# Triangle layers with TensorE's dense work in three pieces, an earlier probability scaling, and more product buffers

## The diff under test

- TensorE's dense work, which stood in six places between the units, stands in three: {W1 of the step before, output projection}, {W2, pair transposes, probability transposes} after unit 5, {hn transposes, v1} after unit 13. The addition of h to the W2 result becomes a transpose that opens the accumulation.
- VectorE's product buffers go from 2 to 5, GpSimd's from 2 to 3.
- VectorE scales the probabilities after product 3 instead of product 5; ScalarE copies the transposed probabilities ahead of the root of the norms.
- The root and VectorE's reciprocal become exp(-0.5 ln(var + eps)) on ScalarE, with one activation table set loaded before the steps.
- The last norm: in the first layer VectorE multiplies by out_g from PSUM and GpSimd adds out_b one step later; in the last layer both are left to the convolution layer, where ScalarE's copies into the image take them as scale and bias.
- In the global layer the norms run four groups ahead instead of three, with moments behind VectorE's key subtraction and the centring ahead of the q copies.

```diff
+D_BUFFERS, P_BUFFERS = 5, 3
...
-                units = ORDINAL[engine]
-                if k >= 2:
-                    return after(n, NU, units[k - 2] + 1)
-                return after(n - 1, NU, units[len(units) + k - 2] + 1)
+                units, buffers = ORDINAL[engine], {"D": D_BUFFERS, "P": P_BUFFERS}[engine]
+                if k >= buffers:
+                    return after(n, NU, units[k - buffers] + 1)
+                return after(n - 1, NU, units[len(units) + k - buffers] + 1)
...
-                        if units:
-                            unit(n, 0)
-                            unit(n, 1)
                         if dense:
                             pe.wait_ge(s["o_copy"], after(prv))
                             pe.wait_ge(s["hT_copy"], after(prv - 1))
@@ -589,32 +589,25 @@
                                                       start=(k == 0), stop=(k == REGIONS - 1))
                             mm.then_inc(s["wo_mm"], 1)
                         if units:
-                            for u in range(2, 6):
+                            for u in range(0, 6):
                                 unit(n, u)
                         if last:
 
                             pe.wait_ge(s["relu_ready"], after(old))
-                            pe.wait_ge(s["on_ready"], after(old - 1))
+                            pe.wait_ge(s["scaled"] if scaled else s["on_ready"], after(old - 1))
+                            for k in range(KC):
+                                nc.tensor.matmul(psum[:, X, k * P:k * P + P], hT[:, k * P:k * P + P], eye, is_transpose=True,
+                                                 start=(k == 0), stop=False, skip_group_check=True)
                             for f in range(FC):
-                                nc.tensor.matmul(psum[:, X, 0:E], reluT[:, f * P:f * P + P], w2[:, f, :],
-                                                 start=(f == 0), stop=False, skip_group_check=True)
-                            for k in range(KC):
-                                mm = nc.tensor.matmul(psum[:, X, k * P:k * P + P], hT[:, k * P:k * P + P], eye,
-                                                      start=False, stop=(k == KC - 1), skip_group_check=True)
+                                mm = nc.tensor.matmul(psum[:, X, 0:E], reluT[:, f * P:f * P + P], w2[:, f, :],
+                                                      start=False, stop=(f == FC - 1), skip_group_check=True)
                             mm.then_inc(s["w2_mm"], 1)
-                        if units:
-                            for u in range(6, 9):
-                                unit(n, u)
                         if prep:
                             pe.wait_ge(s["pair_in"], slot_after_each(nxt))
                             pe.wait_ge(s["v1_high"], after(nxt - 1))
                             for k in range(KC):
                                 mm = nc.tensor.transpose(psum[:, V, k * P:k * P + P], x_pair[:, k * P:k * P + P], eye)
                             mm.then_inc(s["pairT_mm"], 1)
-                        if units:
-                            unit(n, 9)
-                            unit(n, 10)
-                        if prep:
                             pe.wait_ge(s["probs_ready"], after(nxt))
                             a_bank = psum[:, T, :].rearrange("p (h j) -> p h j", j=N)
                             for row in range(2):
@@ -626,20 +619,21 @@
                                                              probs[:, block:block + P], eye)
                             mm.then_inc(s["a_mm"], 1)
                         if units:
-                            unit(n, 11)
+                            for u in range(6, 14):
+                                unit(n, u)
+                        if dense:
+                            pe.wait_ge(s["hn_ready"], after(prv))
+                            for k in range(KC):
+                                mm = nc.tensor.transpose(psum[:, Y, k * P:k * P + P], hn[:, k * P:k * P + P], eye)
+                            mm.then_inc(s["hT_mm"], 1)
                         if prep:
                             pe.wait_ge(s["pairT_copy"], after(nxt))
                             for k in range(KC):
                                 mm = nc.tensor.matmul(psum[:, V, E:2 * E], x_pairT[:, k * P:k * P + P], wv1[:, k, :],
                                                       start=(k == 0), stop=(k == KC - 1))
                             mm.then_inc(s["v1_mm"], 1)
-                        if dense:
-                            pe.wait_ge(s["hn_ready"], after(prv))
-                            for k in range(KC):
-                                mm = nc.tensor.transpose(psum[:, Y, k * P:k * P + P], hn[:, k * P:k * P + P], eye)
-                            mm.then_inc(s["hT_mm"], 1)
                         if units:
-                            for u in range(12, 16):
+                            for u in range(14, 16):
                                 unit(n, u)
...
-                        if dense or last:
-                            if dense:
-                                act.wait_ge(s["mean1"], after(prv))
-                            if last:
-                                act.wait_ge(s["mean2"], after(old))
-                            nc.scalar.activation(root, var_of, ACT.Sqrt, bias=eps).then_inc(s["root"], 1)
                         if prep:
                             act.wait_ge(s["pairT_mm"], after(nxt))
                             act.wait_ge(s["v1_mm"], after(nxt - 1))
                             nc.scalar.activation(x_pairT, psum[:, V, 0:E], ACT.Copy).then_inc(s["pairT_copy"], 1)
-                        if dense:
-                            act.wait_ge(s["rstd"], after_root(n, 5))
-                            act.wait_ge(s["hT_mm"], after(prv - 1))
-                            nc.scalar.activation(hn, h0, ACT.Identity, bias=shift[:, 0:1], scale=rstd[:, 0:1]
-                                                 ).then_inc(s["hn_ready"], 1)
-                        if prep:
                             act.wait_ge(s["a_mm"], after(nxt))
                             act.wait_ge(s["p_ready"], after(nxt - 2, NPL))
                             act.wait_ge(s["d_ready"], after(nxt - 2, ND))
                             nc.scalar.activation(a_sb[nxt.slot], psum[:, T, HD * N:H * N], ACT.Copy)
                             nc.scalar.activation(psum[:, A[nxt.slot], 0:HD * N], psum[:, T, 0:HD * N], ACT.Copy
                                                  ).then_inc(s["a_copy"], 1)
+                        if dense or last:
+                            if dense:
+                                act.wait_ge(s["mean1"], after(prv))
+                            if last:
+                                act.wait_ge(s["mean2"], after(old))
+                            nc.scalar.activation(log, var_of, ACT.Ln, bias=eps).then_inc(s["log"], 1)
+                            act.wait_ge(s["log"], after_root(n, 1, 1))
+                            nc.scalar.activation(near, log, ACT.Exp, scale=-0.5).then_inc(s["root"], 1)
+                        if dense:
+                            act.wait_ge(s["rstd"], after_root(n, 4))
+                            act.wait_ge(s["hT_mm"], after(prv - 1))
+                            nc.scalar.activation(hn, h0, ACT.Identity, bias=shift[:, 0:1], scale=rstd[:, 0:1]
+                                                 ).then_inc(s["hn_ready"], 1)
                         if last:
-                            act.wait_ge(s["rstd"], after_root(n, 5))
-                            act.wait_ge(s["out_stored"], after(old - 1, 16))
-                            nc.scalar.activation(on, psum[:, X, 0:E], ACT.Identity, bias=shift[:, 1:2], scale=rstd[:, 1:2]
+                            act.wait_ge(s["rstd"], after_root(n, 4))
+                            if not scaled:
+                                act.wait_ge(s["out_stored"], after(old - 1, 16))
+                            nc.scalar.activation(on_psum if scaled else on, psum[:, X, 0:E], ACT.Identity, bias=shift[:, 1:2], scale=rstd[:, 1:2]
                                                  ).then_inc(s["on_ready"], 1)
...
+                    nc.scalar.preload_act_table_set("natural_log_exp_and_others")
...
                         if units:
-                            for u in range(0, 4):
+                            for u in range(0, 3):
                                 unit(n, u)
                         if dense:
                             dve.wait_ge(s["wo_mm"], after(prv))
@@ -766,8 +763,7 @@
                             dve.wait_ge(s["hT_mm"], after(prv - 1))
                             nc.vector.tensor_tensor(h0, h0, x_res, ALU.add).then_inc(s["h0_ready"], 1)
                         if units:
-                            unit(n, 4)
-                            unit(n, 5)
+                            unit(n, 3)
                         if prep:
```

(124 more changed lines are left out.)

21 lines of the change are left out of this document (11 added, 10 removed).

## The computation

```python
q, k, v1, v2 = ((x_in @ W).reshape(B, N, N, H, d_k) for W in (Wq, Wk, Wv1, Wv2))   # H = 8, d_k = 32
scores = jnp.einsum('bilhd,bljhd->biljh', q, k) / np.sqrt(d_k)
att = jax.nn.softmax(scores, axis=2)
out = jnp.einsum('biljh,bilhd,bljhd->bijhd', att, v1, v2)
h = x_in + out.reshape(B, N, N, E) @ Wo
h = _layer_norm(h, ln_agg_g, ln_agg_b)
h = jax.nn.relu(h @ W1 + b1) @ W2 + b2 + h
return _layer_norm(h, ln_out_g, ln_out_b)
```

## Baseline

| what | value |
|---|---|
| median of 3 runs | 4797.53 us (4789.62 to 4798.88) |
| the profiled execution, time / span | 4795.72 us / 4793.9 us |
| busy over the span | PE 93%, PEld 80%, DVE 71%, ACT 52%, POOL 45% |
| busy in 240 to 660 us (pair steps of the first layer), of 420 us | PE 417.55, PEld 360.78, DVE 379.75, ACT 289.45, POOL 409.72 |
| busy in 2000 to 2700 us (global layer), of 700 us | PE 655.81, DVE 454.34, ACT 286.59, POOL 72.05 |
| granted TensorE clock over the span, mean | 0.969 |
| products: GpSimd L830, x768 / VectorE L749, x1280 | mean 2377 ns / 1216 ns |
| GpSimd's product by out_g L843 and sum with out_b L845, each | 0.73 us |

### Profiler output for the unedited kernel

One profiled execution on the slowest core, in us unless ns is written; L12 is line 12 of the kernel. 1 busy time (PEld: TensorE's weight loads), 2 busy tenths in 40 slices (PEclk: granted clock), 3 DMA queues, 4 the chain that ended last, 5 costly groups with the idle time before them and its releaser, 6 DMA issues. The chain is left out here.

```text
span 4793.9 us, 211499 instructions
## 1 busy us (share of the span) xinstructions
PE 4481.8 (93%) x88368; PEld 3832.5 (80%) x88368; DVE 3391.9 (71%) x5582; ACT 2487.0 (52%) x6340; POOL 2179.2 (45%) x1192
## 2 busy tenths in 40 slices
PE   8899978999958999999789999998899997899979
PEld 7788867788857888888678888887788886788869
DVE  3799953899945666666656666664599982699968
ACT  4577744667734443434343443433467663577754
POOL 0799950999942000000210000000399990699960
PEclk9999989999979999999899999999999998999989
DMA  3000011000022000000210000002100003000013
GB/s 92 20 25 25 24 57 55 23 24 25 25 64 73 17 13 16 16 14 15 65 60 13 16 13 16 16 12 66 39 26 24 25 23 87 25 24 25 25 49 111
DMA packets 189079, 165.90 MB, mean 35 GB/s; under 512 B 26576, under 2 KB 183760, under 8 KB 188880
## 3 DMA queue, kind: packets, MB, share of 16 engines
q1 hardware_dynamic: 188880, 163.09, 11.2%
HBM read 112.69 MB, written 50.33 MB: 34 GB/s over the span
## 5 line engine op out<-in xcount | busy, mean ns | idle before, releaser
L830 POOL TENSOR_TENSOR tri_work<-tri_v,tri_work 128x1024 f32<-128x1024 f32 x768 | 1803.2, 2377 | 63.0 <-PE tri_psum L573 60.5
L749 DVE TENSOR_TENSOR tri_work<-tri_v,tri_psum 128x1024 f32<-128x1024 f32 x1280 | 1505.1, 1216 | 176.2 <-PE tri_psum L573 162.1
L573 PE MATMUL tri_psum<-tri_work 128*32 128x64 f32 x65536 | 1111.7, 221 | 39.9 <-issue 17.1
L573 PEld LDWEIGHTS tri_psum<-tri_work 128*32 128x32 f32 x65536 | 968.9, 110 | 199.8 <-DVE tri_work L749 73.1
L1320 ACT ACTIVATE global_work<-global_psum,global_work 128x512 f32<-128x512 f32 x512 | 351.6, 687 | 935.0 <-PE global_psum L1270 935.0
L1289 PE MATMUL global_psum<-global_v_parts,global_pT_high 128*128 128x512 f32 x2048 | 774.6, 414 | 8.1 <-DVE global_pT_low L1381 4.6
L1363 DVE TENSOR_REDUCE global_work<-global_work 128x1 f32<-128x512 f32 x512 | 349.5, 683 | 445.5 <-ACT global_work L1320 445.5
L1402 POOL TENSOR_TENSOR global_work<-global_work,global_bp 128x256 f32<-128x256 f32 x64 | 47.1, 736 | 1329.0 <-DVE global_work L1357 1329.0
L1292 PE MATMUL global_psum<-global_v_parts,global_pT_low 128*128 128x256 f32 x2048 | 574.7, 281 | 0.0
L1289 PEld LDWEIGHTS global_psum<-global_v_parts,global_pT_high 128*128 128x128 f32 x2048 | 385.8, 188 | 103.7 <-DVE global_pT_low L1381 23.2
L1270 PE MATMUL global_psum<-global_k_high,global_q_high 128*128 128x512 f32 x1024 | 421.6, 412 | 12.1 <-DVE global_q_low L1340 12.1
(11 more groups left out here) (160 smaller groups left out, 7091.1 us busy)
## 6 DMA issues: line engine op xcount, KB each, us to landing
tri_work<-in_x SPq DMA_DIRECT2D x192, 128.0 KB, 2.0
tri_work<-x SPq DMA_DIRECT2D x192, 128.0 KB, 2.0
x<-tri_work SPq DMA_DIRECT2D x128, 128.0 KB, 1.7
tri_work<-in_x SPq DMA_DIRECT2D x128, 64.0 KB, 2.2
global_work<-x SPq DMA_DIRECT2D x16, 512.0 KB, 4.3
xn<-global_work SPq DMA_DIRECT2D x16, 512.0 KB, 4.9
qT<-global_work SPq DMA_DIRECT2D x32, 256.0 KB, 2.2
global_work<-qT SPq DMA_DIRECT2D x64, 128.0 KB, 2.2
```

The costliest lines, as they stand in the source:

```text
L573: mm = nc.tensor.matmul(psum[32 * g:32 * g + 32, OW, to:to + N], v1_diag[:, at_diag:at_diag + 32], src[:, at_ * N:at_ * N + N], start=(u = ...
L749: nc.vector.tensor_tensor(prod_d[k % 2].rearrange("p (d j) -> p d j", d=CU), v2[:, c:c + CU, :], psum[:, A[n.slot], head * N:(head + 1) * ...
L830: nc.gpsimd.tensor_tensor(prod_p[k % 2].rearrange("p (d j) -> p d j", d=CU), v2[:, c:c + CU, :], a_sb[n.slot][:, h * N:(h + 1) * N].unsque ...
```

## On the chip

Slower: a run takes 3.4% more time than it did.

The changed kernel takes 4958.52 us (median of 4 runs, 4953.69 to 4961.92) against 4797.52 us before: ratio 1.0337, 95% interval [1.0321, 1.0353], 161 us slower. Its profiled span is 4951.8 us, against 4793.9.

What follows compares the result with a forecast made beforehand. A dependency loop through all engines, from the scaling's reciprocal to the next, was taken to bound the pair steps: 8.4, 0.5, 1.28, 1.0, 2.17 and 4.1 make 17.5 us; +220 us over 128 steps gives 5015 us, range 4920 to 5075.

Steps and rivals of the forecast that it cites:

- the ring: Pair steps, triangle layers: scaling, products, last units, W1, relu, exponentials, scaling; 17.5 us a step, 1.7 more than today.
- The other legs: Pair step, reciprocal to relu: 8.4 us to product 8's end with 4 and 5; then 0.5, 1.28, 1.0, 2.17.
- relu to reciprocal: Last leg of the pair step's loop: 5.40 us less the saved table load of 1.28, so 4.1 us.
- 1.7 us on all 128 steps: Both triangle layers: each pair step grows by 1.7 us, +220 us in all.
- The table loads: Between relu and reciprocal in a pair step: the logarithm root saves a table load of 1.28 us.
- The other side: Pair steps: GpSimd's work still sets 14.9 and 14.2 us; kernel near 4650, partly looped 4700; faster by over 0.2%: 0.13.
- More buffers don't shorten it: Pair steps' loop: more product buffers give no shortening, as products 4 to 8 stay behind the scaling in program order.

## Afterwards

### Why the prediction was right in direction and too large in size

The main cause of the 161 us is the place of two products in VectorE's program. The change puts products 4 and 5 behind the scaling of the probabilities, and so into a ring of dependencies that has no slack: scaling, products, TensorE's last units, W1, relu, exponentials, scaling. The steady step of a batch grew from 15.76 us to 17.17 and more. With these two products alone moved back ahead of the scaling the changed kernel took 4815.8 us instead of 4958.5; with them alone moved behind it in the kernel before, that one took 5024.6 instead of 4804.4 on the same chip. About 10 of the 161 us are TensorE's clock instead: in seven steps it fell to the lower level (granted clock 0.50) for some 3 to 4 us, and each of these steps took 1.4 us more.

- **Direction and mechanism.** The prediction said that the new order makes this ring the longest thing in a step, and that neither less work for GpSimd and TensorE nor more buffers can undercut it. The trace shows the ring leg by leg, closing at 17.17 us, with VectorE idle 1.29 us at the reciprocal for the exponentials. ScalarE, VectorE and GpSimd take their queues strictly first in, first out, says the Trainium skill, "PSUM — Partial Sum Buffer", section "Engine vs sequencer instructions"; the trace agrees: product 3 starts only after the addition of x, which waits 1.18 us for the output projection, and with the addition moved behind product 3 it follows product 2 without a wait (five products in 5.73 us).
- **Size of the ring: said 17.5, measured 17.17 us.** The other legs together were said to take 13.35 us and measured 13.36. The mis-sized term is relu to reciprocal, said 5.40 less the table load of 1.28, 4.1 us; it measured 3.81 (499.76 to 503.57). Half of the difference is VectorE's own work: in the trace of before the reciprocal had been held up last by product 5, and in the kernel before with products 4 and 5 behind the scaling, where it does wait for the exponentials, the same stretch is 5.26 us (458.10 to 463.36). A distance between two events is only a dependency's length if that dependency ended the wait. The other half is that taking the load away saves more than its 1.28 us, 5.26 less 3.81: the first exponential now starts before relu's last activation has ended.
- **Number of steps.** The forecast laid 1.7 us on all 128 steps, 217.6 us; the profiled span grew by 157.9. The first four steps of a batch (3.6 us less over the four batches) and the four passages between batches did not grow, which makes 38 us of the difference (20 x 1.7, and 3.6). The other 108 took 1.54 us more each and not 1.7, 17 us; the places outside the steps are 4.6 us shorter. The 1.54 is the ring's 1.41, another 0.04 from the longer second steps of the first layer and 0.09 from the clock, neither of which was in the forecast: they hid part of the mis-sized term, and that was luck.
- **The table loads.** The prediction counted them as saved, and they are: 236 loads of 1.28 us, one pair in nearly every step, have gone from ScalarE, and relu's start to the first exponential is 1.02 us instead of 2.45. The first exponential before and then after:

```profile
444.85 0.32 ACT L675 ACTIVATE tri_psum<-tri_scores,tri_neg_max 128x64 f32 x1
```

```profile
500.78 0.34 ACT L669 ACTIVATE tri_psum<-tri_scores,tri_neg_max 128x64 f32 x1
```

  The Trainium skill says in "ScalarE: Activation LUTs", section "Table sets: the hidden batching unit", that a logarithm followed by an exponential needs one load; the trace agrees: no step of the changed kernel has a load. Its section "What ACT_TABLE_LOAD costs" adds a drain of about 1.38 us to each load of 1.28; here the loads of before took 1.28, with the first exponential 0.01 us behind the load's end and the load 0.02 behind relu's, and without the load the way was 1.43 us shorter: by the measurement no such drain lay on it.
- **The other side was overrated.** The prediction held that without the ring the kernel would run at GpSimd's own 14.9 and 14.2 us a step and end near 4650 us. It would not: with products 4 and 5 ahead of the scaling a second ring of 15.85 us binds (W1, projection, addition of x, products 3 to 5, scaling), and with the addition of x moved behind product 5 as well a third, of 15.75 us through W2 and the last norm's statistics, and the kernel took 4794.9 us, ratio 0.9988 [0.9978, 0.9998]. The relief is real in the engines, and spent on waiting. In the window from 340 to 511 us, for the kernel before and then for the changed one with both moves, the busy times are

```profile
340.00:511.00 171.00, 171.00 (x6015) 147.79 (x6016) 155.47 (x237) 122.35 (x385) 167.81 (x88) 1.00 0.09 25
```

```profile
340.00:511.00 171.00, 159.70 (x6007) 140.41 (x5996) 158.25 (x238) 97.65 (x370) 159.02 (x76) 1.00 0.08 24
```

  (columns: stretch, its length, busy us of PE, PEld, DVE, ACT, POOL, granted clock, DMA share, GB/s). TensorE has 11.3 us of idle time that it had not shown before, ScalarE is busy 24.7 us less, GpSimd 8.8, at the same pace of steps. All three rings share one tail, which the three pieces made: product 7 and 8, unit 13, the hn and v1 piece, units 14 and 15, W1 (2.99 + 2.27 us from product 7 to W1). That this tail is what keeps the gain away once both moves are made was read from the trace; no kernel with a shorter tail and both moves was run.
- **"More buffers don't shorten it"** holds for the ring, but it is half the story: with two buffers for each engine instead of five and three the changed kernel took 5042.3 us. The further buffers remove a wait of product 2 for unit 0 (2.21 us) that this order of TensorE's would have brought.

### What to carry to other kernels

When engines run in program order and hand work around, add up the rings of one step before you count busy time: each place where one engine's next step waits for another's last piece closes one, and an instruction moved by two places in one engine's program can enter the longest ring though every engine does less. Price each leg from an event that really waited for the one before it, and look for the second and third ring too, for a tuned pipeline can have several of almost the same length (here 17.17, 15.85 and 15.75 us), and removing the longest gives only the distance to the next.

### What was not expected of the hardware

- TensorE's granted clock fell to 0.50 inside seven steps of the changed kernel, and inside seven and eight steps of the two variants with the hn and v1 piece behind unit 11 and with only the addition of x moved. Just before it fell TensorE had waited 0.83 and 1.38 us for products, but it waits about as long (0.78 to 0.85 and 1.18 to 1.38) in the steps around, where the clock stays at 1.00, and with two buffers each, where it waits more, the clock never fell in these steps. What brings it down stays open.
- ScalarE's copies into the convolution's image cost more once they carry a per-partition scale and bias (as Identity and no longer as Copy): a mean of 788 ns instead of 617 for 128x512 from PSUM (L1531 and L1525 of the two kernels), 796 instead of 639 and 797 instead of 645 for the two flat copies. With 32 copies of each kind that is 32 x (171 + 157 + 152) ns = 15.4 us of ScalarE, of which the stretch to the end shows 1.3 us.
- An exponential of 128x64 with its sum took a mean of 321 ns instead of 300 in the changed kernel, where the logarithm's table set is active. It costs nothing, as the exponentials start 0.33 us apart in both; the set, or something else that runs at that time, was not told apart.
